# Extra bf16 products on TensorE in its idle stretches, and a rearranged first stage, in a twelve-stage attention and feed-forward kernel

**Profile.** The page is one execution under the profiler, slowest core; times in us unless marked ns, Lnnn a source line. Parts: engine busy times, 40 slices in busy tenths (PEclk is TensorE's granted clock), DMA queues, the critical chain, the costliest instruction groups (busy, mean ns, idle before and its releaser), DMA issues.

```text
span 647.2 us, 7837 instructions
## 1 busy us (share of the span) xinstructions
PE 481.8 (74%) x3019; PEld 351.1 (54%) x3019; DVE 359.8 (56%) x795; ACT 223.2 (34%) x439; POOL 64.6 (10%) x105
## 2 busy tenths in 40 slices
PE   3677638999656816799977565778999999866596
PEld 1545524443336805354434344657888888755496
DVE  7356448773349524777526555336666666634433
ACT  0212420778103301155632123316555555501021
POOL 5201002000013010200005104120000000000000
PEclk9787965999757956589988886968999999977679
DMA  7508200000418693600020000000000000045000
GB/s 299 251 3 177 85 1 0 1 1 2 194 53 333 169 180 135 260 1 1 2 90 8 0 1 0 2 1 1 1 1 1 1 1 2 1 162 228 0 1 6
DMA packets 8000, 42.89 MB, mean 66 GB/s; under 512 B 1050, under 2 KB 4122, under 8 KB 4762
## 3 DMA queue, kind: packets, MB, share of 16 engines
q1 hardware_dynamic: 6811, 33.71, 15.8%
q0 software_dynamic: 1152, 8.68, 3.8%
HBM read 35.69 MB, written 0.08 MB: 55 GB/s over the span
## 4 chain that ended last, share of the span: by engine, by line
PE 58%; DVE 28%; ACT 7%; issue 4%; DMA 2%; POOL 2%; POOLq 0%; DVEq 0%; ACTq 0%
PE banks L257 54%; PE banks L260 4%; DVE small L2044 3%; ACT probs L2119 3%; DVE peaks L1282 3%; DVE weights_lo L2054 2%; DMA region<-in_tree_f,leaf_no 2%; DVE xn L338 1%; POOL mv L344 1%; DVE sbq L1511 1%; ACT weights_hi L2132 1%; DVE tB L1786 1%; DVE xnT L357 1%; DVE tA L792 1%; DVE st L334 1%
## 5 line engine op out<-in xcount | busy, mean ns | idle before, releaser
L1282 DVE TENSOR_REDUCE peaks<-banks 128x1 f32<-128x1024 f32 x64 | 76.8, 1221 | 17.2 <-PE banks L257 17.0
L260 PE MATMUL banks<-p_first,probs 128*128 128x128 f32 x320 | 48.6, 288 | 16.6 <-DVE weights_lo L2054 4.4
L2044 DVE TENSOR_REDUCE small<-banks 128x1 f32<-128x1024 f32 x32 | 38.9, 1217 | 29.3 <-PE banks L257 29.3
L2132 ACT CAST weights_hi<-banks 128x512 fp32r<-128x512 f32 x64 | 35.9, 588 | 54.0 <-PE banks L260 54.0
L260 PEld LDWEIGHTS banks<-p_first,probs 128*128 128x128 f32 x320 | 38.3, 147 | 29.3 <-ACT probs L584 4.9
L1341 ACT ACTIVATE probs<-banks,seen 128x512 f32<-128x512 f32 x64 | 40.3, 685 | 27.2 <-PE banks L257 27.2
L2054 DVE TENSOR_TENSOR weights_lo<-banks,weights_hi 128x512 fp32r<-128x512 f32 x64 | 41.6, 682 | 13.0 <-ACT weights_hi L2132 13.0
L1341 ACT ACTIVATE probs<-banks 128x512 f32<-128x512 f32 x64 | 34.8, 595 | 32.9 <-PE banks L257 32.6
L344 POOL TENSOR_TENSOR mv<-mv,half 128x1 f32<-128x1 f32 x15 | 8.3, 553 | 344.8 <-DVE mv L336 344.8
L257 PE MATMUL banks<-probs,values 128*32 128x256 f32 x512 | 41.7, 395 | 0.4 <-DVE keysT L1303 0.4
L2119 ACT ACTIVATE probs<-banks,nmax 128x1024 f32<-128x1024 f32 x32 | 35.4, 1112 | 11.0 <-DVE nmax L2048 10.9
(11 more groups left out here) (422 smaller groups left out, 922.4 us busy)
## 6 DMA issues: line engine op xcount, KB each, us to landing
region<-in_w_l2f SPq DMA_DIRECT2D x1, 4096.0 KB, 13.0
region<-in_w_l3f SPq DMA_DIRECT2D x1, 4096.0 KB, 12.1
region<-in_w_b SPq DMA_DIRECT2D x1, 3076.0 KB, 10.3
values<-in_ctx SPq DMA_DIRECT2D x2, 1024.0 KB, 7.7
region<-in_w_l0f SPq DMA_DIRECT2D x1, 2048.0 KB, 20.4
keys_l1x<-shared SPq DMA_DIRECT2D x8, 256.0 KB, 3.9
keys_l2x<-probsT SPq DMA_DIRECT2D x8, 256.0 KB
region<-in_w_l3d SPq DMA_DIRECT2D x1, 2048.0 KB, 17.1
```

The costliest lines, as they stand in the source:

```text
L260: return nc.tensor.transpose(o, i, ident[0:n, 0:n])
L1282: nc.vector.tensor_reduce(peaks[:, h // 4 % 2, i:i + 1], ps[:, 2 * a:2 * a + 2, :], AX.XY, ALU.max, negate=True).then_inc(VM.sem, VM.now(( ...
L2044: return nc.vector.tensor_reduce(small[:, half:half + 1], ps[:, 2 * half:2 * half + 2, :], AX.XY, ALU.max)
L2132: nc.scalar.copy(sides(g, c, weights_hi), ps[:, 4 + c % 2, :].rearrange("p (a b) -> p a b", a=4)).then_inc(A.sem, A.now((tag, "e", g, c)))
```

**Timings so far.**

| | us |
|---|---|
| median of three runs | 648.18 |
| lowest, highest | 647.74, 651.8 |
| the profiled execution, its own time | 649.05 |
| its span in the trace | 647.2 |
| TensorE busy (matmuls) | 481.8 |
| VectorE busy | 359.8 |
| ScalarE busy | 223.2 |
| GpSimd busy | 64.6 |
| mean granted TensorE clock | 0.839 |

**Computes.**

```python
s     = (xn * w3 + w2) @ ctx.T            # 128 x 2048
p     = exp(s - max(s, axis=1))
att   = p @ ctx / p.sum(axis=1)
batt  = softmax(max(s, axis=1) + xn @ w1 + b) @ xn
x     = concat(xn, att, xn * att, xn * batt) @ W + b + x
```

**Modification.** Three things are done.

1. A helper `keep(n, bank)` issues n bf16 products of the identity (128x128) into a PSUM bank that holds nothing needed at that point. It is called ahead of TensorE's waits in ten of the twelve stages, and the run ahead of tree f grows from 30 to 44. In three places a wait is put ahead of such a run: for `prelude` in l0f, for the end of the stage before in l1x, and for `l3a.k` in l3a. In l2f one wait for `l2f2.xn` stands between two runs.
2. At the start of the first stage, 24 and then 36 products of the tile of ones (read as bf16) stand on either side of the first transpose. With these, 593 bf16 products are added in all.
3. In the first stage the rows of ones are written by ScalarE (four copies of 32x2048) and no longer by GpSimd; on VectorE the four maxima now come ahead of the mask row. The row of comparisons is kept in `shared` and not in `probsT`.

The diff, cut to its kinds (the other calls of `keep` look like those shown; their sizes are named where the prediction uses them):

```diff
+        def keep(n, bank):
+
+            for _ in range(n):
+                mm(ps[:, bank, 0:P], identb[:, :], identb[:, :])
...
             for g in range(4):
                 pe.wait_ge(A.sem, A.at((tag, "exp", g)))
...
+                if g in (1, 2):
+                    keep(6 if g == 1 else 3, 7)
...
-        def hidden_vector(dve):
-
+        def shown_vector(dve):
 
             loaded(dve, "mask")
-            z = probsT[96:97, :, :].rearrange("p a b -> p (a b)")
+            z = shared[96:97, :]
             vl(dve, nc.vector.tensor_scalar(z, keysT[96:97, :].bitcast(I32), 0.0, None, ALU.is_equal))
+
+        def hidden_vector(dve, g):
...
-            dve.wait_ge(G.sem, G.at("shown"))
+            dve.wait_ge(A.sem, A.at(("shown", 0)))
...
+                oneb = one[:, :].bitcast(BF16)[:, 0:P]
+                pe.wait_ge(G.sem, G.at("const"))
+                for _ in range(24):
+                    mm(ps[:, 6, 0:P], oneb, oneb)
                 loaded(pe, "first")
                 start_tensor(pe, tag)
+                for _ in range(36):
+                    mm(ps[:, 6, 0:P], oneb, oneb)
                 loaded(pe, "ctxT")
...
-                hidden_vector(dve)
-                loaded(dve, "rows")
...
-                ctx_vector(dve, tag, 1, -1.0)
+                shown_vector(dve)
+                ctx_vector(dve, tag, 1, -1.0, hidden_vector)
...
+                act.wait_ge(G.sem, G.at("const"))
+                for t in range(4):
+                    nc.scalar.copy(keys_r["l1x"][96:128, t, :].rearrange("p (a b) -> p a b", b=P),
+                                   bc(one[96:128, :], 1, [32, KT_N, P])).then_inc(A.sem, A.now(("shown", t)))
...
-                pool.wait_ge(G.sem, G.at("l0x.rstd"))
-                nc.gpsimd.memset(keys_r["l1x"][96:128, 0, :].bitcast(F32), 1.0).then_inc(G.sem, G.now("shown"))
-                pool.wait_ge(G.sem, G.at("shown"))
-                gl(pool, nc.gpsimd.memset(keys_r["l1x"][96:128, 1:4, :].bitcast(F32), 1.0))
...
+                keep(16, 6)
                 start_tensor(pe, tag)
+                keep(3, 6)
                 pe.wait_ge(V.sem, V.at("l1a.xn.T"))
...
-            for _ in range(WARM):
-                mm(ps[:, 0, 0:P], identb[:, :], identb[:, :])
+            keep(44 if n == "f" else WARM, 0)
...
+                keep(6, 0)
                 pe.wait_ge(V.sem, V.at(("l3x.q", 0)))
                 against_context(0)
+                keep(18, 0)
                 pe.wait_ge(V.sem, V.at(("l3x.qlo", 0)))
...
+                pe.wait_ge(A.sem, A.at("l3a.k"))
+                keep(60, 1)
```

More of the change, by code:

```diff
@@ L391, in ctx_plan @@
             V.plan((tag, "m", 0))
+            if nh == 1:
+                V.plan("mask.any", "mask.row")
             for g in range(nh):
@@ L526, in self_tensor @@
                    True).then_inc(T.sem, T.now((tag, "s", g)))
+            keep(6, 7)
             for g in range(4):
@@ L548, in self_tensor @@
             m.then_inc(T.sem, T.now(tag + ".fold"))
+            keep(10, 7)
         def self_vector(dve, tag, scale):
@@ L705, in hidden_vector @@
             dve.wait_ge(V.sem, V.at("mask.any"))
-            dve.wait_ge(G.sem, G.at("shown"))
+            dve.wait_ge(A.sem, A.at(("shown", 0)))
             nc.vector.tensor_scalar(keys_r["l1x"][96:97, 0, :], z, seen[96:97, 1:2], HIDDEN, ALU.mult,
                                     ALU.mult).then_inc(V.sem, V.now("mask.row"))
+            loaded(dve, "rows")
+            nc.vector.tensor_tensor(xb[:, :], xs[:, x_at["l0x"], :], at["l0x_b"], ALU.add)
+            vl(dve, nc.vector.tensor_tensor_reduce(tC[:, :], xn[:, :], at["w1"], 1.0, 0.0, ALU.mult, ALU.add,
+                                                   small4[:, 0:1]))
         ramped, steps = probs[0:4, 0, 0:64], probs[0:64, 0, 64:64 + H]
@@ L734, in l0x @@
             start_plan(tag)
-            V.plan("l0x.q", "mask.any", "mask.row")
-            G.plan("shown", "prelude", "pairs")
+            V.plan("l0x.q")
+            G.plan("prelude", "pairs")
+            A.plan(*(("shown", t) for t in range(4)))
             ctx_plan(tag, 1)
@@ L981, in _ @@
             def _(pe):
+                pe.wait_ge(G.sem, G.at("prelude"))
+                keep(14, 0)
                 start_tensor(pe, tag)
@@ L1169, in _ @@
                 loaded(pe, pack)
+                if masked:
+                    pe.wait_ge(V.sem, V.at(before))
+                keep(18, 0)
                 start_tensor(pe, tag)
@@ L1253, in _ @@
                 fold(QUADS - 1).then_inc(T.sem, T.now(tag + ".o"))
+                keep(18, 6)
                 pe.wait_ge(V.sem, V.at(tag + ".o"))
                 mm(ps[:, 3, 0:P], tB[:, :], w("o")).then_inc(T.sem, T.now(tag + ".y"))
+                keep(4, 6)
             @on("dve")
@@ L1376, in _ @@
                 mm(ps[:, 2, 0:P], xnT[:, :], w[:, 2 * P:3 * P]).then_inc(T.sem, T.now("l1a.qkv"))
+                keep(7, 7)
                 pe.wait_ge(V.sem, V.at("l1a.qkv"))
@@ L1382, in _ @@
                 mm(ps[:, 6, 0:P], tA[:, :], tE[:, :]).then_inc(T.sem, T.now("l1a.num"))
+                keep(14, 7)
                 turn_tensor(pe, "l1a.o", tF[:, :], "l1a.o", 7)
+                keep(3, 1)
                 pe.wait_ge(V.sem, V.at("l1a.o.T"))
@@ L1560, in _ @@
                 pe.wait_ge(G.sem, G.at("prelude"))
+                keep(24, 1)
                 turn_tensor(pe, "l1f.xh", tA[:, :], "l1f.xh")
@@ L1672, in _ @@
             def _(pe):
+                keep(16, 7)
                 start_tensor(pe, tag)
@@ L1755, in _ @@
                 m.then_inc(T.sem, T.now("l3x.vo"))
+                keep(16, 0)
                 turn_tensor(pe, "l2f1.h", tA[:, :], "l2f1.h", 3)
@@ L1768, in _ @@
                 mm(ps[:, 7, 0:P], tB[:, :], at["w_b.l2f_p"]).then_inc(T.sem, T.now("l2f.ap"))
+                keep(26, 0)
+                pe.wait_ge(V.sem, V.at("l2f2.xn"))
+                keep(12, 0)
                 turn_tensor(pe, "l2f2.h", tB[:, :], "l2f2.h", 6)
@@ L1948, in _ @@
             def _(pe):
+                keep(20, 0)
                 start_tensor(pe, tag)
+                keep(3, 0)
                 pe.wait_ge(V.sem, V.at("l3x.xn.T"))
@@ L2182, in _ @@
             def _(pe):
+                keep(40, 0)
                 start_tensor(pe, tag)
@@ L2211, in _ @@
                 mm(ps[:, 4, 0:P], tB[:, :], at["w_c.p"]).then_inc(T.sem, T.now("l3a.p"))
+                keep(14, 1)
                 turn_tensor(pe, "l3a.yn", tE[:, :], "l3a.yn", 5)
@@ L2216, in _ @@
                 m.then_inc(T.sem, T.now("l3a.fc"))
+                keep(11, 1)
                 pe.wait_ge(V.sem, V.at("l3a.fc"))
@@ L2301, in _ @@
             def _(pe):
+                keep(16, 1)
                 start_tensor(pe, tag)
```

2 lines of the change are left out of this document (removed).

**Outcome.** The edit saved 3.3% of the run time.

| | before | changed |
|---|---|---|
| median of the runs, us | 649.99 (647.74 to 652.09, 4 runs) | 628.83 (626.12 to 631.02, 4 runs) |
| profiled execution, us | 649.05 | 628.98 |
| its span, us | 647.2 | 626.9 |
| mean granted clock | 0.839 | 0.892 |

The ratio is 0.967, with a 95% interval of 0.964 to 0.970: the change is 21 us faster, and the forecast of 628 (619 to 639) held. Not every term in it did. The forecast started from three runs of before with a median of 648.18; a fourth run, of 652.09, moved that median to 649.99. Medians here are of all runs, and ratios leave out runs in a slower state (more than 1.5% above the fastest), which were one of six of the kernel with the high parts on ScalarE (616.0 us without it) and one of the eleven of before beside it.

A forecast was written before the change was run, and what follows sets the result against it. TensorE held 58% of the chain of waits and VectorE 28%, with the clock low in short stages. Gains by stage less 0.5 for the products summed to 19.9 us, 649.05 to 629.15, less 0.87: 628 us (619 to 639).

The forecast's parts named there:

- First stage: Without GpSimd's memsets and with each maximum following its score, the first exponential starts at 12.95, not 19.64: 6.7 us.
- Products' own cost: Added products that stick out of TensorE's waits: 0.5 us lost in all, between 0 and 3.6.
- l1a: Nine products and three transposes on l1a's chain, all low before: 2.0 us gained, between 0 and 2.4.
- Tree f: Forty-four products close the gap before the sum; clock rises about 3.5 us earlier: 1.8 us, bounds 0 and 3.7.
- l3f: First sixteen expert products of l3f at the high clock: 1.2 us, of some 1.9 that can be had.
- l2f: Three products and a transpose (0.7), half a chance of faster scores: 1.2 us, bounds 0 and 2.
- l3a: Gather 1.5, products behind it 0.4, wide projections 0.5: 2.4 us gained, bounds 0 and 5.
- l3x: First twelve score products high (2.75), query products 0.4, second head's scores and transposes 1.05: 4.2 us, bounds 0 and 6.3.
- rival B: Clock is lifted but falls again in the next gap, losing half of 13.7 us: 635, up to 641; 18%.
- Rival A: The clock is not lifted, the first stage gives 4.8 us and products stick out by 1: 644.4 us; 6%.
- Rival D: Slower: ScalarE's copies of ones take 4.6 us each, and the clock is not lifted: 652.5 us; 3%.

The follow-up runs named there:

- the kernel with the high parts on ScalarE: Changed kernel plus 50 products in l3x's waits; ScalarE makes both splits' high parts, GpSimd only the low parts behind l2f's route: 618.23 us.
- the one-row products: Changed kernel with every added product, and the 30 ahead of each tree sum, cut to one row of both operands: 652.56 us.

**Why the prediction was right.**

By its own terms, from the two traces:

- **First stage, 6.7 forecast, 6.9 measured to the first exponential and 7.1 over the stage.** Every step is where it was put: `tA` done at 5.65, scores from 7.96 (8.3 forecast) in 3.65 us (3.8), first exponential at 12.76 (12.95). The scores do start behind the 36 products and not when the context lands, 0.56 us later than without them (7.40), which the forecast had as 0.9. Alone and without the products it gave 5.2; the 60 products buy the other 2, in their place.
- **Rows of ones on ScalarE, 0.** 1.8 us each (2.2 forecast), over at 9.3 with 3.4 us to spare.
- **Products' own cost, 0.5.** l0f, l1x and l2x, which have only this term, did not get longer.
- **l1a, 2.0: 2.3.** **Tree f, 1.8: 2.0**, the run ending where the sum starts. The clock rose 0.3 us into the sum and not 4.6, so 4.3 earlier; the forecast had 3.5, for which it gave no row. **l2a, 0.9: 1.1**; VectorE's small operation is the late one, 3.1 us in place of 2.1, since it starts earlier and ends with GpSimd's. **l3f, 1.2: 2.2**: the clock was high from its start, and as feared VectorE's gating behind the table load is what TensorE waits for now.
- **l2f, 1.2: 1.9 up to the third norm, then 0.7 lost.** I had no term for the part behind the norm, where TensorE waits 4.2 us for `tB` and comes out low.
- **l3a, 2.4: 1.4.** The gather fell from 3.79 to 2.05 as forecast, and the steps behind it gave 0.7 (0.4 forecast). The 40 products ahead of the stage end 3.0 us before the next real step, and the clock fell again ahead of the projections. It was low for their first 6.8 us, where before it had been low for 4.5, so what was put down as a gain of 0.5 was a loss of 1.1: from the norm to the gather is 22.8 us and was 21.7.
- **l3x, 4.2: 1.5.** This term failed. To the first score it gained 0.4 and over the first twelve 2.4 (2.75 forecast). The second head took 1.47 us as hoped, but here VectorE and ScalarE set the pace: from the first score product of the second head to that of the third is 8.2 us in the changed kernel (419.58 to 427.81) and was 8.3 before. So the speed turned into a longer wait, the clock fell in it (at 427.2), and the low stretch moved into the third head: 2.7 us given back up to the first weighing. The long loop behind it gave 1.4, unpriced. That is rival B, in one stage. With the wait filled the stage took 156.7 and 157.5 us, 4.4 and 3.6 under before, which is my term's size; but with the wait unfilled it took 156.3 and 156.5 in two other kernels and 159.6 to 159.8 in three traces. So the traces show where the 2.7 us went in the changed kernel, and leave open what decides it.
- **Outside the sum:** l0a 1.2, l1f beside tree f -0.5 and l2x 0.8, by where the clock fell. They made up for part of l3x, and that was luck. In the second trace of the same kernel l0a gave nothing and l1f as a whole 5.1.

So the total of 20.3 us in the spans (19.9 forecast) is a sum of mostly right terms, with 2.7 too much for l3x and 1.0 for l3a against some 4 that came from stages without a term or above it. That it came within 0.4 us is in part luck. Rival A, that the clock is not lifted, is refuted by the mean clock; but the one-row products show it as a live danger, since they did exactly that. The row at 206.38, which the prediction held against it, doesn't speak against it: the clock had risen at 206.2, ahead of that run. Rival D asked for copies of 4.4 us; they take 1.8.

The Trainium skill's rule behind rival B, that the ramp costs under 1% of a span (page "TensorE: Matmul & The Clock Gate", section "Part 1: The HAM clock gate"), does not hold here: the products alone gave 15.7 us, 2.4%, and by the mean clocks the low level held for (1 - 0.839) x 647.2 / 0.5 = 208 us of the span before and 135 after. The same section says that the number of cold products changes from run to run of one kernel; the two traces of the changed kernel agree, with l1f at 73.0 and 69.4.

**What to carry to other kernels.**

A run of full-array products that ends where the next real step begins can put that step at the high clock, and this is time gained only where TensorE's step is the last one waited for; where another engine sets the pace, the gain turns into a wait, and the clock may fall in it. Ask of a clock term not only "will it be high here" but "what does the next wait become". And before filling a wait of TensorE, look at what makes it: here one of 4.2 us came from two operations of GpSimd beside VectorE's chain, and moving them shortened their stage by 7 us (5.2 without added products), where 593 products gave 15.7 in all.

**What the runs showed of the hardware.**

- Products of one row and 128 columns keep TensorE busy (11.91 of 12.0 us) and leave the granted clock at 0.50; products of 128 rows, busy 7.96 of 10.9 us, go with 1.00.
- Beside a long elementwise operation of GpSimd, VectorE's SBUF-to-SBUF operations end just behind it: 1.89 and 4.58 us for ones that take 0.34 and 0.28 alone, 3.10 for one of 0.17. Its operations out of PSUM are not held: the copy L1860 took 0.17 us in the middle of GpSimd's `ctx_lo` in the kernel with the high parts on ScalarE. ScalarE's two copies of 1.9 us beside `xn` held nothing (0.34).
- Where the low stretches fall differs between executions of one kernel: l1f took 73.0 and 69.4 us in two traces, low for 10.2 us less in the second, and eight runs of the changed kernel lie between 623.5 and 631.0, at mean clocks of 0.895 and 0.882.
